# A DLRM tower on one core: ten tables looked up instead of six, and the pair products as 32-column matmuls

### What is the reference?

```python
e = jnp.stack([tbl_0[ids[:, 0]], ..., tbl_25[ids[:, 25]]], axis=1)      # 2048 x 26 x 128
sd = jnp.einsum('bfd,bd->bf', e, dense)                                 # 26 products with the dense vector
ss = jnp.einsum('bfd,bgd->bfg', e, e)
iu, ju = jnp.triu_indices(26, k=1)
z = jnp.concatenate([dense, sd, ss[:, iu, ju]], axis=1)
h = jnp.concatenate([z, dense], axis=1)                                 # 2048 x 607
h = jnp.maximum(h @ W_top1 + b_top1, 0.0)                               # 512
h = jnp.maximum(h @ W_top2 + b_top2, 0.0)                               # 256
y = h @ W_top3                                                          # 2048 x 1
```

### What does the change do?

Ten tables are looked up, in five pairs of two, and 16 are gathered. A table pair's one-hots are made in four units of two chunks, 512 columns at a time, in a ring of four units. The 27 vectors of two samples stand interleaved in `vectors`, so that a sample's vectors are columns at a step of two. The products of one sample are one matmul of 32 stationary columns (27 and five that are not read later) and 27 moving ones; four samples are in turn, each into another group of 32 columns of the array and of 32 partitions of PSUM. Half of the batches of products are copied out by ScalarE and half by VectorE, each in one instruction over 128 partitions, and 36 DMAs a tile put them in order as three chunks of up to 128 rows for the first layer. Loops are unrolled. TensorE looks up all of tile t, transposes and multiplies its first half, does layer 1 of tile t-1, transposes the second half, does layer 2 of t-1, and multiplies the second half. Tables are loaded through three staging places.

```diff
-LOOKED_UP = [2, 4, 6, 7, 8, 10]
+LOOKED_UP = [2, 4, 6, 7, 8, 10, 14, 16, 18, 21]
+COLUMNS = 32
+CGROUPS = P // COLUMNS
+RUN = TILE // CGROUPS
-BQ = P // QUAD // BATCHES
+BQ = RUN // BATCHES
+UNITS = 4
+UC = CHUNKS // UNITS
+RING = 4
+PAIR = 2 * VECTORS
+KC = 3
+ROWS = [2, 5, 8, 11, 14, 18, 20, 24, 26]
+FIRST = [sum(ROWS[:n]) for n in range(len(ROWS))]
+MOVES = CGROUPS * len(ROWS)
...
+        def regroup(queue, t, cgroups):
+            for c in cgroups:
+                for n, r in enumerate(ROWS):
+                    queue.dma_start(pairs[FIRST[n]:FIRST[n] + r, :, c * RUN:(c + 1) * RUN],
+                                    grams[c * COLUMNS:c * COLUMNS + r, KC * n:KC * n + KC, :]
+                                    ).then_inc(regrouped, 16)
...
+            def look_up(t, pair):
+                number = block_of(t, pair)
+                bank_free(number)
+                for n in range(UNITS):
+                    unit = unit_of(t, pair, n)
+                    pe.wait_ge(onehot_made, unit + 1)
+                    for c in range(UC):
+                        for h in range(2):
+                            l, chunk = 2 * pair + h, n * UC + c
+                            to = ps_v[number % 2][:, h * TILE:(h + 1) * TILE]
+                            a = onehot[:, unit % RING, c, h, :]
+                            nc.tensor.matmul(to, table_hi[:, l, chunk, :], a, start=chunk == 0 and h == 0, stop=False,
+                                             skip_group_check=True)
+                            last = nc.tensor.matmul(to, table_lo[:, l, chunk, :], a, start=False,
+                                                    stop=chunk == CHUNKS - 1, skip_group_check=True)
...
-                for q in range(BQ):
-                    s = u * P + (k * BQ + q) * QUAD
-                    last = nc.tensor.matmul(
-                        ps_g[k % 2][:, q, 0:QUAD * MOVING],
-                        vectors[:, s:s + QUAD, :].rearrange("p s v -> p (s v)"),
-                        vectors[:, s:s + QUAD, VECTORS - MOVING:VECTORS], start=True, stop=True)
+            def multiply(t, k):
+                if k % (BATCHES // SUBS) == 0:
+                    vectors_ready(t, k * SUBS // BATCHES)
+                if t > 0:
+                    pe.wait_ge(act_grams if k % 2 == 0 else dve_grams, 2 * (t - 1) + k // 2 + 1)
+                for q in range(BQ):
+                    for c in range(CGROUPS):
+                        s = c * RUN + k * BQ + q
+                        first = s // 2 * PAIR + s % 2
+                        last = nc.tensor.matmul(ps_g[k][c * COLUMNS:(c + 1) * COLUMNS, q, 0:VECTORS],
+                                                vectors[:, first:first + 2 * COLUMNS - 1:2],
+                                                vectors[:, first:first + PAIR - 1:2], start=True, stop=True)
+                last.then_inc(products, 1)
...
+            for t in range(tiles):
+                for pair in range(LB):
+                    if t == 0:
+                        pe.wait_ge(lo_made, 2 * pair + 2)
+                    look_up(t, pair)
+                if t == 0:
+                    pe.wait_ge(eye_in, 16)
+                    pe.wait_ge(spare_zeroed, 1)
+                turn(t, 0)
+                multiply(t, 0)
+                multiply(t, 1)
+                if t > 0:
+                    layer1(t - 1)
+                turn(t, 1)
+                if t > 0:
+                    layer2(t - 1)
+                multiply(t, 2)
+                if t > 0:
+                    layer3(t - 1)
+                multiply(t, 3)
+            layer1(tiles - 1)
+            layer2(tiles - 1)
+            layer3(tiles - 1)
...
+        def gram_places(k):
+            return (ps_g[k][:, :, 0:VECTORS].rearrange("p q j -> p j q"), grams[:, :, k * BQ:(k + 1) * BQ])
...
+                for c in range(UC):
+                    chunk = n * UC + c
+                    last = nc.vector.tensor_scalar(onehot[:, unit % RING, c, :, :], spread[:, 2 * pair:2 * pair + 2, :],
+                                                   rown_sb[:, chunk:chunk + 1], None, ALU.is_equal)
+                last.then_inc(onehot_made, 1)
...
+            for n in range(UNITS):
+                make_onehot(0, 0, n)
+            for pair in range(LB):
+                split_table(2 * pair)
+                split_table(2 * pair + 1)
+                if pair + 1 < LB:
+                    for n in range(UNITS):
+                        make_onehot(0, pair + 1, n)
...
+            for t in range(tiles):
+                put_x(t)
+                if t > 0:
+                    for pair in range(1, LB):
+                        for n in range(UNITS):
+                            make_onehot(t, pair, n)
+                for g in range(GB):
+                    block_out(t, LB + g)
+                if t > 0:
+                    split_x(t - 1)
+                    split_pairs(t - 1)
+                else:
+                    dve.wait_ge(lo_made, ITEMS)
+                gram_out(t, 1)
+                for m in range(M1):
+                    if t + 1 < tiles:
+                        make_onehot(t + 1, 0, m)
+                    if t > 0:
+                        split_r1(t - 1, m)
+                for g in range(GB):
+                    block_out(t, LB + GB + g)
+                if t > 0:
+                    weigh(t - 1, 0)
+                    weigh(t - 1, 1)
+                gram_out(t, 3)
```

More of the change, by code:

```diff
@@ L137, in build_dlrm_tower @@
         w3_sb = sb("w3_sb", [P, M2], F32)
[L138 removed]
         b1_sb = sb("b1_sb", [P, M1], F32)
         b2_sb = sb("b2_sb", [P, M2], F32)
+        ones = sb("ones", [P, 1], F32)
         eye_sb = sb("eye_sb", [P, P], F32)
         rown_sb = sb("rown_sb", [P, CHUNKS], F32)
[L143 to L147 removed]
+        idx = sb("idx", [P, tiles * SUBS, FEATURES], I32)
@@ L156, in build_dlrm_tower @@
-        pairs_lo = sb("pairs_lo", [P, JJ, TILE], F32R)
+        pairs_hi = sb("pairs_hi", [P, KC, TILE], F32R)
+        pairs_lo = sb("pairs_lo", [P, KC, TILE], F32R)
         r1_hi = sb("r1_hi", [P, M1, TILE], F32R)
         r1_lo = sb("r1_lo", [P, M1, TILE], F32R)
[L161 to L177, removed]
+        sizes = [VECTORS * RUN, KC * TILE, 2 * TILE, TILE]
+        work = sb("work", [P, sum(sizes)], F32)
@@ new lines, in build_dlrm_tower @@
+        at = [sum(sizes[:n]) for n in range(len(sizes) + 1)]
+        grams = work[:, at[0]:at[1]].rearrange("p (j q) -> p j q", j=VECTORS)
+        pairs = work[:, at[1]:at[2]].rearrange("p (k s) -> p k s", k=KC)
+        r1 = work[:, at[2]:at[3]].rearrange("p (m s) -> p m s", m=2)
+        r2 = r1
+        y = work[0:1, at[3]:at[4]]
+        staged = [work[:, n * STAGE:(n + 1) * STAGE] for n in range(STAGES)]
+        w1_raw = work[:, 0:KC * UPPER1].rearrange("p (k n) -> p k n", k=KC)
+        slots = vectors[:, 0:PAIRS * PAIR].rearrange("p (s v w) -> p s v w", v=VECTORS, w=2)
@@ L188, in build_dlrm_tower @@
+        staged_in = [sem(f"staged_in{n}") for n in range(STAGES)]
         w1_in = sem("w1_in")
-        rounded = sem("rounded")
         summed = sem("summed")
[L191 to L197, removed]
@@ L198, in build_dlrm_tower @@
-        rows_used = [sem(f"rows_used{u}") for u in range(SUBS)]
-        gathering = sem("gathering")
+        hi_made = sem("hi_made")
+        lo_made = sem("lo_made")
+        spare_zeroed = sem("spare_zeroed")
         spread_in = sem("spread_in")
@@ L202, in build_dlrm_tower @@
         onehot_used = sem("onehot_used")
+        rows_in = [[sem(f"rows_in{u}_{g}") for g in range(GB)] for u in range(SUBS)]
         turned = [sem(f"turned{b}") for b in range(2)]
         vectors_out = [sem(f"vectors_out{b}") for b in range(2)]
+        x_in = [sem(f"x_in{n}") for n in range(2)]
+        x_put = sem("x_put")
         x_hi_out = sem("x_hi_out")
         x_split = sem("x_split")
[L207 to L211, removed]
+        products = sem("products")
+        act_grams = sem("act_grams")
+        dve_grams = sem("dve_grams")
+        regrouped = sem("regrouped")
         pairs_hi_out = sem("pairs_hi_out")
@@ L248, in _, with load_ids @@
-            sp.sem_inc(y_sent, FREE)
-            load_idx(0, 0, 0)
-            load_spread(0, 0)
+            by_place = ids.rearrange("(t c u q) f -> c u q t f", t=tiles, c=CGROUPS, u=SUBS)
+            def load_ids(first, end, into):
+                for c in range(CGROUPS):
+                    for u in range(SUBS):
+                        to = idx[c * COLUMNS:(c + 1) * COLUMNS, first * SUBS + u:(end - 1) * SUBS + u + 1:SUBS, :]
+                        sp.dma_start(to, by_place[c, u, :, first:end]).then_inc(into, 16)
@@ L260, in _ @@
[L260 to L276, removed]
@@ L296, in _ @@
+            for t in range(tiles):
+                if t > 0:
+                    grams_ready(sp, t - 1)
+                    regroup(sp, t - 1, range(CGROUPS))
+                    if t + 1 < tiles:
+                        load_x(t + 1)
```

(191 more changed lines are left out.)

574 lines of the change are left out of this document (187 added, 387 removed).

### What did one profiled run look like?

One profiled execution on the slowest core, in us unless ns is written; L12 is line 12 of the kernel. 1 busy time (PEld: TensorE's weight loads), 2 busy tenths in 40 slices (PEclk: granted clock), 3 DMA queues, 4 the chain that ended last, 5 costly groups with the idle time before them and its releaser, 6 DMA issues.

```text
span 513.8 us, 9569 instructions
## 1 busy us (share of the span) xinstructions
PE 403.2 (78%) x2992; PEld 385.1 (75%) x2992; DVE 300.2 (58%) x888; ACT 342.8 (67%) x1142; POOL 319.8 (62%) x324
## 2 busy tenths in 40 slices
PE   0464867997589978897899967897779967897767
PEld 0463757996589968896899957896779957896766
DVE  0793755953766636855557536765557546765451
ACT  0363599359972799448992799548992699548942
POOL 5757877777776477737776477747877477730000
PEclk9987688998989968998689979999799979999779
DMA  4955221252223412242122611252112321210000
GB/s 69 364 214 113 52 53 51 54 113 64 50 52 59 89 47 52 51 83 66 47 57 56 92 47 47 51 75 80 44 52 59 94 52 51 51 31 0 0 1 1
DMA packets 22395, 34.54 MB, mean 67 GB/s; under 512 B 8424, under 2 KB 16240, under 8 KB 22256
## 3 DMA queue, kind: packets, MB, share of 16 engines
q0 software_dynamic: 10240, 20.99, 15.6%
q1 hardware_dynamic: 11712, 13.40, 12.2%
q10 hardware_dynamic: 432, 0.00, 0.0%
HBM read 34.37 MB, written 0.01 MB: 67 GB/s over the span
## 4 chain that ended last, share of the span: by engine, by line
PE 43%; ACT 36%; issue 9%; DMA 4%; DVE 4%; POOL 3%; SPq 1%; ACTq 0%; DVEq 0%
ACT work L533 26%; PE ps_h L373 7%; PE ps_g L359 7%; PE ps_h L377 7%; PE ps_h L374 7%; ACT work L539 6%; PE ps_v L340 5%; PE ps_v L325 5%; PE ps_v L326 5%; DMA vectors<-in_small_tables 3%; POOL rows L305 3%; ACT vectors L520 2%; DVE work L674 2%; DMA rows<-in_tbl,idx 2%; ACT pairs_hi L548 1%
## 5 line engine op out<-in xcount | busy, mean ns | idle before, releaser
L305 POOL DMA_INDIRECT rows<-in_tbl,idx x320 | 319.6, 999 | 135.5 <-issue 101.9
L533 ACT COPY work<-ps_g 32x48 f32<-32x48 f32 x752 | 176.7, 235 | 20.7 <-PE ps_g L359 8.5
L359 PE MATMUL ps_g<-vectors 128*128 128x104 f32 x1024 | 153.7, 315 | 35.5 <-ACT work L539 24.4
L359 PEld LDWEIGHTS ps_g<-vectors 128*128 128x128 f32 x1024 | 145.8, 228 | 45.3 <-ACT work L539 30.4
L645 DVE TENSOR_SCALAR onehot<-spread,rown_sb 128x256 fp32r<-128x256 int32 x384 | 118.3, 375 | 14.6 <-DMA rown_sb<-in_row_numbers 14.4
L325 PE MATMUL ps_v<-onehot,table_hi 128*128 128x256 f32 x384 | 99.1, 295 | 23.6 <-DVE table_lo L735 18.4
L674 DVE COPY work<-ps_g 32x48 f32<-32x48 f32 x272 | 66.5, 244 | 67.5 <-PE ps_g L359 63.5
L326 PE MATMUL ps_v<-onehot,table_lo 128*128 128x256 f32 x384 | 97.4, 290 | 0.0
L325 PEld LDWEIGHTS ps_v<-onehot,table_hi 128*128 128x128 f32 x384 | 76.7, 200 | 24.8 <-DVE table_lo L735 18.4
L520 ACT COPY vectors<-ps_v 128x512 f32<-128x512 f32 x56 | 62.0, 1107 | 31.0 <-PE ps_v L326 24.7
L326 PEld LDWEIGHTS ps_v<-onehot,table_lo 128*128 128x128 f32 x384 | 76.8, 200 | 0.0
(11 more groups left out here) (46 smaller groups left out, 294.7 us busy)
## 6 DMA issues: line engine op xcount, KB each, us to landing
spread<-in_looked_ids SPq DMA_DIRECT2D x8, 768.0 KB
rows<-in_tbl,idx POOLq DMA_INDIRECT x320, 2.5
vectors<-in_small_tables SPq DMA_DIRECT2D x4, 512.0 KB, 11.8
work<-in_w_pairs SPq DMA_DIRECT2D x1, 1536.0 KB, 16.5
rows<-in_small_tables SPq DMA_DIRECT2D x2, 512.0 KB, 13.0
x<-in_dense SPq DMA_DIRECT2D x8, 128.0 KB
wd_raw<-in_w_dense SPq DMA_DIRECT2D x1, 512.0 KB, 10.7
w_raw<-in_w SPq DMA_DIRECT2D x1, 512.0 KB, 11.9
```

What stands on the lines that cost most here:

```text
L305: nc.gpsimd.indirect_dma_start(rows[u][:, n, :], None, tables[f], bass.IndirectOffsetOnAxis(ap=idx[u][:, f:f + 1], axis=0),).then_inc(rows ...
L359: last = nc.tensor.matmul(ps_g[k % 2][:, q, 0:QUAD * MOVING], vectors[:, s:s + QUAD, :].rearrange("p s v -> p (s v)"), vectors[:, s:s + QU ...
L533: last = nc.scalar.copy(*share(u, k, s, g))
```

### How long did it take before?

| | |
|---|---|
| time, median of 3 runs | 516.13 us (515.06 to 516.22) |
| span of the profiled execution | 513.8 us |
| TensorE matmul busy | 403.2 us (78%) in 2992 matmul records |
| TensorE weight load busy | 385.1 us (75%) |
| ScalarE busy | 342.8 us (67%) |
| GpSimd busy | 319.8 us (62%) in 324 instructions |
| VectorE busy | 300.2 us (58%) |
| chain that ended last, by engine | PE 43%, ACT 36%, issue 9%, DMA 4%, DVE 4%, POOL 3% |

### Faster or slower?

The edit cost 13.6% of the run time.

The changed kernel takes 586.15 us (583.89 to 587.24, four runs) where the kernel before takes 516.17 us beside it: a ratio of 1.136, 95% interval 1.133 to 1.139. It is slower by 70 us. The prediction was 499 us, 455 to 548.

What follows compares the result with a forecast made beforehand. The prediction took TensorE's work, no longer GpSimd's gathers, to bound the kernel: tile 0 ending at 92 us, seven tiles of 54 us and a 27 us tail give 497 us, 499 us as timed, range 455 to 548.

Steps and rivals of the forecast that it cites:

- the 36 regrouping transfers fit under the look-ups: Transfers ordering the products: claimed hidden under TensorE's look-ups (160 a tile, 19 us), with no time of their own given.
- the prediction's 54 us: Steady tile: TensorE's look-ups 19, layers 9, transposes about 4, Gram 15, plus some 7 us of waits at evacuations.
- the end of tile 0 at 92 us: Start of the kernel: ten tables split and looked up before tile 0 is done, weights after them; ends at 92 us.
- the tail: End of the kernel: 27 us after seven tiles, with the last regrouping included.
- the 497 us that the prediction added up to: Whole kernel: end of tile 0 at 92 us, seven tiles of 54 us, tail of 27 us; 499 us as timed.
- a slow Gram of 0.045 us a record: Rival: small matmuls do not overlap between column groups; tile 62 us, kernel 555 us; slower overall was given 0.37.
- The gathers stopped being the limit: GpSimd: 8 gathers fewer a tile, 32 at 1.25 us are 40 us, so it no longer sets the time.
- The Gram got cheaper: Gram on TensorE: 512 records a tile at an estimated 0.029 us, a quarter of 0.116 us, 15 us a tile.

### Why was the prediction wrong?

- **The main cause.** The changed kernel sends 1.28 MB of ids, broadcast to all partitions, once a tile of 256 samples, just ahead of the Gram matmuls (the pair products), and both things that hang on DMAs suffer from it: TensorE's unrolled instructions, 0.80 MB where the looped kernel before had 0.10 MB, and the 36 small transfers that put the products in order (the regrouping). Without that transfer the kernel took 509.1 us instead of 586.15. Without the regrouping it took 548.0 us, without both 443.8 us. So the ids cost 77 us beside the regrouping and 104 us without it, the regrouping 38 us beside the ids and 65 us without them. The costs do not add up because the two run side by side in a tile: TensorE stands for 12.9 us inside the Gram and then waits only 3.4 us for the products.
- **What set the time of a tile** in the changed kernel was the regrouping: of 63.7 us, 38.8 us are the 36 transfers and 24.9 us what must follow before the next 36 can start. Without the ids a tile took 52.3 us, 11.4 us less, and 8.9 us of these are the regrouping's own (29.9 us). TensorE's idle stretch lay beside it: with that stretch taken away by a loop (as many matmuls, but three quarters of the products left out), and all transfers in place, TensorE waited 98.2 instead of 32.4 us for the regrouped products, and the kernel took 595.7 us.
- **That the stall is one of instructions** is shown in two ways. In a run in which TensorE's Gram was a loop from tile 1 on, with the ids transfer in place and the regrouping left out, the program came to 0.46 MB, the idle time inside the Gram from 120 to 480 us fell from 97.7 to 2.1 us, and tile 0, whose Gram was still unrolled, kept a stretch of 9.3 us. The loop also made the Gram half as fast, so that this run shows less of the gain (523.9 us) than the idle time suggests. And the packed traces of the changed kernel and of the one without regrouping have the packets themselves. The 49 packets of the instruction queue are 16 KB each, for 12,611 TensorE instructions, about 256 a packet. The seven long stretches begin 1,536 instructions apart, which is six such packets, at the same counts in both kernels; in each, one instruction packet lands, and TensorE goes on 1.2 to 1.6 us later (in one tile, 282.94 and 284.42 us). That packet took only about 1 us once it had started; what was late was its start, at the very end of the ids transfer: in the changed kernel from 1.8 us before to 0.4 us after the last ids packet ended (ids from 266.20 to 283.76 us, instructions at 282.01 us).
- **How the queues share the DMA engines** was not seen. The Trainium skill's page "DMA: Bandwidth & Descriptors", section "Queues, rings and completion order", says that a DMA engine takes turns between its queues, a packet each. The trace does not tell on which engine a packet ran, so no run here shows these turns; in the changed kernel it shows no instruction packet starting in the first 15 us of any of the seven ids transfers.
- **The failed step: "the 36 regrouping transfers fit under the look-ups."** The prediction put no price on them. At the 0.3 to 0.4 us that issuing one transfer took in the kernel before, 36 would be 11 to 14 us, and the look-ups take 19 us. SyncE spent 0.84 us on each when nothing disturbed it (30.4 us for 36) and 38.8 us on the 36 in a tile with ids, 1.47 us each from the sending of the ids on. The products are then on the path: a tile without the ids transfers took 52.3 us, one without regrouping as well 45 us. That the kernel without the ids, at 509.1 us, comes near the predicted 499 us is luck: its tile was set by the regrouping, where the prediction's 54 us were TensorE's work.
- **The step that was missing.** The prediction counted unrolling as nothing and did not look at the ids transfer, which grew from 0.77 to 1.28 MB. In the kernel before, whose TensorE program was a loop, TensorE stood idle ahead of the Gram without a releaser for 0.2 us in two tiles (200 to 314 us), though ids were sent in them as well. The look-ups start 0.12 us apart; a Gram record of the changed kernel takes 0.014 us, so it uses up instructions many times as fast.
- **The start.** I put the end of tile 0 at 92 us and it came at 120 us. 10.7 us of that are a stall of the same kind, in tile 0's first Gram, where no regrouping runs yet. Where the rest comes from was not tried; the trace shows that VectorE's first one-hot began at 25.6 us, when the first ids had landed, and SyncE was held for 19 us issuing the other tiles' ids for the gathers, with seven tables behind them.
- **The sum.** The start is 28 us over, six tiles at 63.7 us instead of 54 are 58 us, the last tile at 49.4 us gives 4.6 us back and the tail is 6.5 us over: 88 us together, which is the distance from the 497 us that the prediction added up to the span of 585.4 us. The one way to a longer time that it named, a slow Gram of 0.045 us a record and 555 us in all, did not happen.
- **What was right.** The gathers stopped being the limit: GpSimd waited 179.6 us for others. The Gram got cheaper, its idle time aside, and more than expected: 0.014 us a record, 7 us a tile, where I had estimated 0.029 and 15. Without the two transfers a tile took 45 us against 57 before, and the kernel 443.8 us against 516.
- **The small matmuls cost less than estimated.** One record took 14 ns with four column groups in turn. The Trainium skill's page "TensorEngine Tiling (Array Packing)", section "Instruction Overhead", puts about 60 cycles on each matmul; at 2.4 GHz that is an estimate of 25 ns, and here the measured 14 ns decide. The Trainium skill says on that page, under "Key Properties", that tiles work independently; the 14 ns fit that. No run used one column group alone, so that the groups run beside each other is not shown.
- **TensorE's clock** made it somewhat worse; by how much was not measured. After 13 us without work the granted clock was 0.50 (280 to 295 us), the lower level of 1.2 GHz, and the layer matmuls started 0.21 us apart instead of 0.12. In the run without both transfers it was 1.00 for the whole tile, 2.4 GHz.
- **Moving the ids is not enough.** With nothing left out and the ids sent behind the regrouping, the kernel took 554.3 us: the regrouping was back at 29.9 us, but the stall moved to the second half's Gram (8.2 us in the middle of a batch).

### What carries over to other kernels?

An unrolled program is itself a stream of DMA data: where instructions are short (14 ns here), look at which large transfer is in flight at that moment, and suspect missing instructions where an engine stands in the middle of a batch with "issue" as the releaser; whether an instruction packet lands just before it goes on tells. Taking such a stretch away gains nothing while another chain, here the regrouping, sets the tile. Price many small transfers by their issue, each 0.8 us here, not by their bytes, and ask whether that sum fits under the work beside it. When two causes stand side by side in a tile, leave out each and both: here they gave 77 and 38 us one at a time, and 142 us together.

### What did the runs show of the hardware?

- A broadcast of 1.28 MB took 19 us to land; with the gathers and the regrouping beside it the 16 DMA engines were 0.82 busy and moved 98 GB/s in all. The regrouping went from 0.83 to 1.47 us a transfer beside it.
- TensorE stopped at the same instructions with and without regrouping, 1,536 apart from tile to tile, and went on 1.2 to 1.6 us after an instruction packet of 16 KB had landed. With the ids sent later it went on through layer matmuls and transposes for 13 us after the transfer had begun.
- Copies out of PSUM into the interleaved pairs took 0.64 us on ScalarE and 0.69 us on VectorE for 128x512, where the copies into the old layout took 1.11 and 1.10 us. A one-hot of 512 columns took 0.47 us (14.88 us for 32), less than twice the 0.28 us of 256 columns.
- A loop of 16 Gram records, run seven times a batch, took 7.6 us for half a tile and the unrolled Gram 3.8 us, its idle time aside.
